# First layer: products of two units in one batch at odd steps, and the side bank's tasks moved to them

### What is the reference?

```python
# first layer, attention
kv = (xn @ w_kv_down) @ w_kv_up
k, v = kv[..., :HD], kv[..., HD:]
q = xn @ w_q
att = softmax(where(causal, (q @ k^T) * 64 ** -0.5, -inf))   # 16 heads
x = x + (att @ v) @ w_out + fp4_ffn(xn)
# second layer: relative-bias attention with 16 heads of 8, and a ternary feed-forward
```

### What does the change do?

The products of units k - 3 (small) and k - 2 (big) are issued together at odd steps k; even steps have none. The side bank's tasks of both steps are issued in the odd one: those of the even step directly behind the products, those of the odd step at its end as before. The output products are entered one position later, the normalisations too, and the loop has one more step. The rings and their places, the buffers, and every single instruction stay as they are.

```diff
--- before.py
+++ after.py
@@ -226,8 +226,8 @@
 
             ORDER = [0, 7, 1, 6, 2, 5, 3, 4]
             UNITS = PAIRS * TPB
-            AHEAD, BEHIND = 2, 1
-            STEPS0 = UNITS + 3
+            AHEAD = 2
+            STEPS0 = UNITS + 4
             assert sorted(ORDER) == list(range(TPB)) and TILES == TPB == PAIRS
 
             def unit(k):
@@ -276,9 +276,9 @@
                 found = []
                 if pos < 4 and it + 1 < PAIRS:
                     found.append(("KKQQ"[pos], it + 1, pos % 2))
-                if pos == (4 if it < PAIRS else 1) and it:
+                if pos == (4 if it < PAIRS else 2) and it:
                     found.append(("out", it - 1, 1))
-                if pos == 6 and k < UNITS:
+                if pos == 7 and k < UNITS:
                     found.append(("out", it, 0))
                 return found
 
@@ -718,16 +718,20 @@
                         scores(later, (0,) if unit(later)[3] else (0, 1))
                     if k < UNITS:
                         turned(k, 0)
-                    if 0 <= k - BEHIND < UNITS:
-                        product(k - BEHIND, 0)
+                    if k % 2 and 0 <= k - 3 < UNITS:
+
+                        product(k - 3, 0)
+                        product(k - 2, 0)
+                        product(k - 2, 1)
+                    if k % 2:
+                        others(side_at(k - 1))
                     if later and unit(later)[3]:
                         scores(later, (1,))
-                    if 0 <= k - BEHIND < UNITS and unit(k - BEHIND)[3]:
-                        product(k - BEHIND, 1)
                     others(half_at(k))
                     if k < UNITS and unit(k)[3]:
                         turned(k, 1)
-                    others(side_at(k))
+                    if k % 2:
+                        others(side_at(k))
 
             @block1.scalar
             def _(act):
@@ -1065,9 +1069,9 @@
                         stage, q = QUANT_AT[k]
                         (scale_of if stage == "scale" else spacing_of)(q)
                     tables(k)
-                    if pos == 4 and k < UNITS:
+                    if pos == 5 and k < UNITS:
                         normalise(it, 0)
-                    if pos == 0 and it:
+                    if pos == 1 and it:
                         normalise(it - 1, 1)
```

### Where does the old version spend its time?

One profiled execution on the slowest core, in us unless ns is written; L12 is line 12 of the kernel. 1 busy time (PEld: TensorE's weight loads), 2 busy tenths in 40 slices (PEclk: granted clock), 3 DMA queues, 4 the chain that ended last, 5 costly groups with the idle time before them and its releaser, 6 DMA issues. The chain is left out here.

```text
span 551.2 us, 9203 instructions; the slowest of 8 cores (543.7 to 551.2 us)
## 1 busy us (share of the span) xinstructions
PE 489.0 (89%) x3629; PEld 329.2 (60%) x3629; DVE 340.8 (62%) x522; ACT 308.7 (56%) x617; POOL 93.6 (17%) x100
## 2 busy tenths in 40 slices
PE   2699798999998999999999999984379999999995
PEld 1356676786686687687687787762126534345342
DVE  3459856757738758668677766835167856837300
ACT  1558466857745766756757747533400464554683
POOL 1014425201701703012030030306000000000000
PEclk9959899999998999999999999996855999999999
DMA  7613001400300200300300303844695000000000
GB/s 216 160 13 78 1 1 25 103 1 2 77 1 1 77 2 1 77 2 1 78 1 0 77 2 50 203 108 57 175 131 62 1 1 1 1 2 0 2 1 19
DMA packets 25666, 25.00 MB, mean 45 GB/s; under 512 B 11020, under 2 KB 21168, under 8 KB 25496
## 3 DMA queue, kind: packets, MB, share of 16 engines
q1 hardware_dynamic: 24988, 22.94, 19.8%
q10 hardware_dynamic: 636, 1.48, 0.9%
HBM read 13.23 MB, written 2.76 MB: 29 GB/s over the span
## 5 line engine op out<-in xcount | busy, mean ns | idle before, releaser
L597 PE MATMUL slot<-k_st,q_st 128*128 128x512 f32 (+3 forms) x384 | 110.2, 407 | 4.7 <-DMA k_st<-k_st 4.0
L1448 ACT ACTIVATE pT<-slot 128x1024 f32<-128x1024 f32 x64 | 64.0, 1026 | 77.7 <-PE slot L1346 69.8
L766 ACT ACTIVATE prob<-slot,negmax 128x1024 f32<-128x1024 f32 (+7 forms) x128 | 94.4, 743 | 19.0 <-DVE negmax L925 12.8
L1497 DVE TENSOR_REDUCE nm_half<-slot 128x2 f32<-128x1024 f32 x64 | 75.0, 1220 | 40.6 <-PE slot L1326 36.7
L923 DVE TENSOR_REDUCE negmax<-slot 128x1 f32<-128x1024 f32 (+3 forms) x64 | 65.4, 1022 | 50.1 <-PE slot L599 49.5
L778 ACT ACTIVATE probT<-slot 128x512 f32<-128x512 f32 (+2 forms) x112 | 59.2, 545 | 61.8 <-PE slot L613 61.3
L613 PE MATMUL slot<-ident,prob 128*128 128x128 f32 x576 | 84.4, 281 | 8.5 <-ACT xqT L802 3.2
L597 PEld LDWEIGHTS slot<-k_st,q_st 128*128 128x128 f32 x384 | 65.3, 198 | 28.4 <-issue 19.6
L630 PE MATMUL yspace<-probT,v_sb 128*64 128x128 f32 x1152 | 77.5, 279 | 2.4 <-DVE y_sb L951 2.4
L613 PEld LDWEIGHTS slot<-ident,prob 128*128 128x128 f32 x576 | 64.2, 145 | 15.5 <-ACT r_sb L817 5.0
L630 PEld LDWEIGHTS yspace<-probT,v_sb 128*64 128x64 f32 x1152 | 62.1, 137 | 13.4 <-issue 10.5
(11 more groups left out here) (211 smaller groups left out, 615.0 us busy)
## 6 DMA issues: line engine op xcount, KB each, us to landing
k_st<-k_st SPq DMA_DIRECT2D x32, 256.0 KB, 4.0
band<-x_vals SPq DMA_DIRECT2D x1, 2048.0 KB, 18.6
band<-x_vals SPq DMA_DIRECT2D x1, 1792.0 KB, 21.8
ks_all<-k_rows SPq DMA_DIRECT2D x4, 384.0 KB, 11.8
wkv_all<-in_L_attn_w_kv_up_dram SPq DMA_DIRECT2D x1, 1024.0 KB, 9.9
k_rows<-k_out ACTq DMA_DIRECT2D x2, 384.0 KB
qs_all<-q_rows SPq DMA_DIRECT2D x4, 192.0 KB, 18.0
q_rows<-q_out ACTq DMA_DIRECT2D x3, 192.0 KB
```

Source lines behind the costliest of these rows:

```text
L597: nc.tensor.matmul(ps[:, base + o:base + o + m], q_st[it % 2][a][:, i * P:(i + 1) * P], k_st[it % 2][a][r][:, o:o + m], start=(r == 0), st ...
L766: op = nc.scalar.activation(prob_at(k)[:, a, 0:w], at_slot(task)[:, base:base + w], ACT.Exp, bias=negmax[:, pos, a:a + 1], accum_out=sums[ ...
L1448: freeing(nc.scalar.activation(pT[hp][kt % PT_DEEP][:, :, :], ring(("x", z, n))[:, :].rearrange("p (j t) -> p j t", t=BANK), ACT.Exp), ("x ...
L1497: freeing(nc.vector.tensor_reduce(nm_half[:, h, :, p * QT + i], ring(("m", z, u))[:, :].rearrange("p (a t) -> p a t", t=BANK), AX.X, ALU.m ...
```

### What were the times without the change?

| what | value |
|---|---|
| time before, median of 3 (lowest to highest) | 554.21 us (552.35 to 560.35) |
| the profiled execution's own time | 553.0 us |
| its span, slowest core (5) | 551.2 us (cores 543.7 to 551.2) |
| mean granted TensorE clock, core 5 | 0.944 |
| TensorE matmuls busy | 489.0 us (89%) |
| VectorE busy | 340.8 us (62%) |
| ScalarE busy | 308.7 us (56%) |
| GpSimd busy | 93.6 us (17%) |

### What was expected?

The prediction took TensorE to bound the first layer's loop: 554.2 us, less 4.9 for fewer batches, less 2.4 for the y_sb wait, plus 2 for side-bank waits, gives about 549 us, range 543 to 556.

### Faster or slower?

Slower: a run takes 5.4% more time than it did.

The changed kernel takes 585.32 us (median of 4; 584.65 is the lowest), the kernel before, timed beside it, 553.56 us. In some executions of any of these kernels the cores of one die, or of both, are granted a lower clock and take some per cent longer; ratios and comparisons of cores leave these out. The ratio is 1.0543, 95% interval 1.0436 to 1.065: slower by 5.4%, about 32 us, where about 5 us less were forecast.

A forecast was written before the change was run, and what follows sets the result against it.

The forecast's parts named there:

- TensorE is the bound: First layer's loop: TensorE busy 38.79 of 40 us late on, so only its own savings or new waits move the time.
- y_sb wait: Normalisation reads the finished half before the next half's first product is due, so 2.4 us of waiting goes.
- The saving: Products of values in the first layer's loop: 32 batches instead of 64, about 0.15 us each, 4.9 us saved on TensorE.
- the term for added waits: Odd steps: two key or query products share one bank; waits for it, 2.2 us before, grow by some 2 us.
- The forecast's way to the slower side: In 14 odd steps ScalarE, blocked behind the batch, costs TensorE about 1 us each: 561 us; over 2% slower: 0.05.

### Why was the prediction wrong?

**What was predicted.** 549 us (543 to 556): TensorE is the bound, fewer batches save it 4.9 us, a y_sb wait of 2.4 us goes, and 2 us of waits for the side bank come. Measured: 585.32 us against 553.56, 5.4% slower.

**The saving was right in kind and size.** 64 batches of products became 32, and the group's busy time fell from 77.5 to 72.7 us: 4.8 us against 4.9 forecast. That it matches so closely is in part luck: two of the new batches ran at a lower clock (3.27 and 3.80 us instead of 2.19), and with the key and query products of the later pairs left out of both kernels the saving was 5.9 us. The y_sb wait of 2.4 us is gone.

**The step that failed is the term for added waits: 2 us forecast, and 26.9 us more idle time on TensorE measured, net of the waits that went.** The forecast counted only waits for the side bank (the bank of the key, query and output products). It had none for the two half banks (those of the transposes, the values and the feed-forward tasks): it said that ScalarE would be held back and copy transposes late, and gave that no price. It took a TensorE busy for 38.79 of 40 us as a bound that only its own work or a few waits can move. But the products that lay between the transposes were also the cover under which ScalarE and VectorE emptied the banks. With product and query product gone from an even step, TensorE asked for the next half bank after 1.2 us instead of 4.3, and the second half of the big unit's transposes stood 2.44 us for a bank. From 280 to 320 us it was then busy 36.00 us of 40.

**The main cause: in the new order TensorE asks for PSUM banks before they are copied out, and waits.** In the first layer's loop it was idle 16.5 us before and 43.9 us after. Both parts of the change do it. Moving only the side bank's tasks of the even step behind the product of the odd one gave 569.82 us, 16.3 us more than before. Batching the products too gave the changed kernel, 15.5 us more again. Batching the products alone gave 581.63 us, 28.1 us more, because then the side bank is asked for too early (13.6 us of waits behind the key copies and 7.7 behind the output's). Where the key and query products of the later pairs were left out, the batch still cost 9.0 us (536.91 against 527.93, one execution each), with 13.7 us more of TensorE's idle time in the loop against 5.9 us saved.

**Which bank: not the one forecast.** The forecast let the wait for the side bank grow by 2 us. In the changed kernel TensorE never waits for it. It waits for the two half banks, whose copies by ScalarE come late (probT, r_sb, W1T, hqT): idle time before their tasks is 10.7 us of the loop before and 41.2 us after. The group of transposes alone has 27.9 us where it had 8.5.

**The forecast's way to the slower side had half of the mechanism.** It said that ScalarE, which works in order, stands at the side product behind the batch, for 14 us and 561 us in all. ScalarE did stand there: 50 us, against 7 before, and in the place at 204 us this delayed a copy of transposes and cost TensorE 0.70 us. But freeing ScalarE brought little back. With ScalarE taking these tasks behind its exponentials it stood there 16.0 us, and the kernel took 587.60 us. With them directly behind its first copies it still stood there 34.2 us, and the cores took 576.6 us in the median against 578.0, at an equal clock up to 6 us less. The rest of the wait moved, to the maxima, to r_sb, to the side bank. A reading that fits, and that no run isolates: two copies of a side product (1.2 us on ScalarE, then 1.4 us on VectorE) now fall in the same short stretch as the copies of the half-bank tasks, in whatever order.

**The clock took a further part, which the forecast left out.** All matmuls except the products are the same and took 10.0 us more on the slowest core (411.5 to 421.5 us). Its mean granted clock fell from 0.944 to 0.935. The full-speed time so lost is 551.2 x 0.056 = 30.9 us before and 583.3 x 0.065 = 37.9 us after, so the clock explains at most 7.0 of the 10.0 us, an estimate from these four numbers. What makes up the rest stays open. After the wait of 2.44 us at 48 us the granted clock was 0.60 of full speed, mostly its lower level of 1.2 GHz. From 70 to 110 us it was 0.90 where it was 1.00 before, from 110 to 150 us 0.96 against 1.00, and from 150 to 190 us 1.00 against 0.96 before, where the y_sb wait stood. From 190 to 350 us it was 1.00 in both. The Trainium skill, page "TensorE: Matmul & The Clock Gate", section "HAM oscillation — how this bites in real kernels", describes a kernel whose TensorE waits in every round and pays for each wait again at the lower clock. This trace agrees in part: in the loop's first 100 us the granted clock stood at 0.50 to 0.63 behind waits of 2.44, 3.98, 2.38 and 2.00 us, and at 1.00 behind one of 2.16 us.

**Joining the side bank to the half banks is no remedy.** The Trainium skill, page "Perfetto Trace Analysis", section "Matmuls", says that independent matmul groups should rotate through different PSUM banks, so that the copies of one overlap the matmuls of the next. Rotating the half-bank and side tasks through three banks in one ring made the kernel before slower, 563.18 against 553.02 us, and the changed kernel took 588.63 us with it. The trace shows why this rotation did not help: a key or query product holds its bank for two copies, and the ring, which hands its banks out in turn, waits for just that bank (7.4, 6.5 and 6.4 us for the three groups of tasks that waited most).

**What stays open.** The two parts measured one by one (16.3 us and, without key and query products, 9.0) leave about 6.5 us of the 32; as the two interact, no run splits the loss cleanly. How far a third half bank used by no side task would cure the batch wasn't measured, so that the time between two fills is at fault, and not the copies, rests on the timelines and on what reordering ScalarE did not bring back. The later place of the output products and normalisations wasn't varied by itself.

### What carries over to other kernels?

On an engine that is 97% busy, work that lies between two requests for the same buffer is not only load but cover: before moving it, compare the distance between the two fills (here 4.3 us, then 1.2) with the time that the emptying takes (a copy, or two in a row), on every ring of buffers. Gathering small switches into a batch gives the switch cost once for each batch, here about 0.15 us, and that is soon lost to one wait of 0.7 us. If a wait mostly changes its name as the emptying engine is reordered, look at the spacing of the fills next.

### What did the runs show of the hardware?

A batch of products of values (64 columns wide) between other matmuls cost 0.15 to 0.18 us beyond its matmuls: 4.8 us for 32 batches in the changed kernel, 5.9 us without the key and query products. The granted clock fell behind waits of 2.44 us (to 0.60 in the following 4.2 us) and, in another place of the changed kernel, of 2.00 us (to 0.50 in the following 2.1 us, where eight value products took 2.05 us against 1.06 to 1.16 elsewhere). Behind a wait of 2.16 us, ending at 109.3 us, it stayed at full speed. The stretches behind the 2.00 us and the 2.16 us:

```profile
122.00:124.10 2.10, 2.08 (x10) 2.10 (x11) 0.38 (x3) 1.66 (x6) 0.00 (x0) 0.50 0.00 0
109.30:112.70 3.40, 3.40 (x43) 2.77 (x43) 2.73 (x7) 0.00 (x0) 0.79 (x1) 1.00 0.76 185
```
